# Routing in a mixture-of-experts kernel: a slot table built by one-hot products, rows gathered per expert tile, results added to the output by accumulating scatters

## The chip, the cores and the metric

The kernel runs on one core of a Trainium2 chip. The metric is the device time of one execution in microseconds (us), median of several runs. TensorE is written PE, VectorE DVE, ScalarE ACT, GpSimd POOL, SyncE SP.

## The reference

A graph layer over 6250 nodes of 256 features: a graph convolution plus a linear-attention block, both added to x, and then a mixture-of-experts feed-forward layer. Only the last one is touched by the change. Cut to it, with `x1` for what the first part gives:

```python
xt = layernorm(x1)                                  # 6250 x 256
probs = softmax(xt @ Wr + br)                       # 8 experts
top_p, top_idx = top_k(probs, 2)
weights = top_p / top_p.sum(-1)
xn = layernorm(xt)
h = gelu((xn * ln_g[e] + ln_b[e]) @ W1[e] + b1[e])  # 256 -> 1024, exact gelu
y = h @ W2[e] + b2[e]                               # 1024 -> 256
out = x1 + sum over the 2 chosen e of weights * y
```

## The kernel before, in words

Tokens lie in 49 tiles of 128 (`NT`), one token in each partition; `acc` in SBUF holds `x1`. The kernel is a row of blocks; in each, every engine has its own program, they meet by semaphores, and a barrier stands between two blocks.

The first block (`b1`, until about 1660 us) does the graph part and the attention. POOL gathers rows by indirect DMA there, a 128x256 tile each (L478).

The second block (`b4`) routes. DVE, PE and ACT make the logits of all tiles. DVE then picks the two best experts, counts, and places the 98 x 128 (token, choice) pairs (`ACOLS` = 98) into slots sorted by expert, each expert's range rounded up to 256 slots. `pos`, as integers in `idx`, says in which slot a pair lies. There are 56 tiles of 256 slots (`ETILES`). ACT writes the doubly normalised rows `z3` of a token tile, four tiles in turn (L1399), and POOL scatters each tile twice, once per choice, into `xs_d` in DRAM (`send`, L1516). SP loads the owners of the tiles and the weights of the first two.

The third block (`b5`) runs the experts, one tile of 256 slots after the other. For tile t, SP loads rows of `xs_d` into `xs` (two buffers), and two 1 MB weight matrices into `E1` and `E2` (two buffers each). PE's order is: `up(t)` (48 products, into eight column blocks of 128), `turn(t+1)` (4 transposes of the next tile's rows), `down(t)` (48 products). ACT's order is: `gelus(t)`, `scale(t+1)` (L1673), `upper_w2(t+1)` (L1691). DVE's order is: `split_w(t+1)` (a CAST and a TENSOR_TENSOR of 128x2048), `split_h(t)`, `split_x(t+1)`, `lower_w2(t+1)` (a TENSOR_TENSOR of 128x2048), `take(t)` (adds the bias to PE's result, L1719). Each operand of a product is split in a high and a low part, three products for one. SP stores the result to `ys_d`.

The fourth block (`b6`) goes over the 49 token tiles: POOL gathers the two result rows of each token from `ys_d` (L1809), DVE multiplies them with the gates `wgt` and adds them to `acc` (L1830, L1831), SP stores the tile (L1848).

The loads of a later tile are released as follows: `ahead(t)` on SP waits until DVE has split the previous `E1` before it loads that of t+2, and for `take(t)` before it loads the small vectors.

Of the kernel before, what the change touches and what calls it, by code (L numbers as in the profile page):

```python
# [161 lines left out]
def gps_layer(nc, w, out, NODES, EDGES):  # L162
# [36 lines left out]
    xs_d = dram("xs_d", (ETILES * TILE_TOKENS, C))  # L199
    ys_d = dram("ys_d", (ETILES * TILE_TOKENS, C))  # L200

    outer = ExitStack()
    with outer:
# [29 lines left out]
        with c1:  # L233
# [121 lines left out]
            xs_zero = sem("xs_zero")  # L355
# [127 lines left out]
            def _(sp):  # L483
# [66 lines left out]
                for n in range(2, PAIRS + 1):  # L550
                    load_pair(n)
                    sp.dma_start(xs_d[(n - 2) * 4 * P:(n - 1) * 4 * P, :].rearrange("(t p) c -> p t c", p=P),
                                 zrow[:].unsqueeze(1).broadcast_to([P, 4, C])).then_inc(xs_zero, 16)
                for n in range(PAIRS - 1, ETILES // 2):
                    sp.dma_start(xs_d[n * 4 * P:(n + 1) * 4 * P, :].rearrange("(t p) c -> p t c", p=P),
                                 zrow[:].unsqueeze(1).broadcast_to([P, 4, C])).then_inc(xs_zero, 16)
                sp.wait_ge(xs_zero, 16 * (ETILES // 2))
# [687 lines left out]
        idx = sb("idx", [P, NT, 2], I32)  # L1245
# [5 lines left out]
        part_mem = sb("part", [P, SPLIT])  # L1251
# [28 lines left out]
        with c4:  # L1280
# [17 lines left out]
            z3 = sb("z3", [P, 4, C])  # L1298
            ring = sb("ring", [P, 2, 4], I32)
# [15 lines left out]
            placed = sem("placed")  # L1315
            z3_ready = sem("z3_ready")
            ring_ready = sem("ring_ready")
            sent = [sem(f"sent{n}") for n in range(4)]
# [6 lines left out]
            def _(sp):  # L1325
                sp.wait_ge(owners, 1)
# [4 lines left out]
                for t in range(2):  # L1331
                    e = expert_of(t)
                    load_up(sp, e, t, ahead)
                    load_vectors(sp, e, t, ahead)
                    load_down(sp, e, t, ahead)
                sp.wait_ge(ahead, 8 * 16)

            @block.tensor
            def _(pe):
# [32 lines left out]
                pe.matmul(bank[2][:, EXPERTS:2 * EXPERTS], ones[:], counts[:], start=True, stop=True).then_inc(summed, 1)  # L1372

            @block.scalar
            def _(a):
# [13 lines left out]
                turn_u(NT - 1, 0)  # L1389
                a.wait_ge(diff_ready, 1)  # L1390
                a.activation(second[:], second[:], ACT.Exp).then_inc(exp_ready, 1)

                a.wait_ge(norms_ready, 1)

                def rows(i, c):

                    n = 4 * i + c
                    at_least(a, sent[c], i * 32)
                    a.activation(z3[:, c], tile_of(n), ACT.Identity,  # L1399
                                 bias=var[:, bass.ds(n, 1)], scale=rstd2[:, bass.ds(n, 1)]).then_inc(z3_ready, 1)  # L1400

                for c in range(4):
                    rows(0, c)
                with a.Fori(1, LH) as i:
                    for c in range(4):
                        rows(i, c)
                rows(LH, 0)

            @block.vector
            def _(v):  # L1410
# [81 lines left out]
                link(v.tensor_copy(idx[:].rearrange("p n a -> p a n"), pos[:].rearrange("p (a n) -> p a n", a=2)))  # L1492
                v.sem_inc(placed, 1)

                v.wait_ge(exp_ready, 1)
                link(v.tensor_scalar(first[:], second[:], 1.0, None, ALU.add))
                link(v.reciprocal(wgt[:, 0, :], first[:]))
                link(v.tensor_tensor(wgt[:, 1, :], wgt[:, 0, :], second[:], ALU.mult))

            @block.gpsimd  # L1500
            def _(pool):
                def send(i, s, tiles=2):
                    for c in range(2 * s, 2 * s + tiles):
                        at_least(pool, sent[c], i * 32)
                    pool.sem_inc(hold, 1)
                    n = 4 * i + 2 * s
                    pool.tensor_copy(ring[:, s, 0:2 * tiles], idx[:, bass.ds(n, tiles), :].rearrange("p n a -> p (n a)"))\
                        .then_inc(ring_ready, 1)
                    pool.wait_ge(ring_ready, 2 * i + s + 1)
                    pool.sem_inc(hold, 1)  # L1510
                    for c in range(tiles):
                        pool.wait_ge(z3_ready, n + c + 1)
                        pool.sem_inc(hold, 1)
                        for j in range(2):
                            at = 2 * c + j
                            pool.indirect_dma_start(  # L1516
                                out=xs_d, out_offset=bass.IndirectOffsetOnAxis(ap=ring[:, s, at:at + 1], axis=0),
                                in_=z3[:, 2 * s + c, :], in_offset=None).then_inc(sent[2 * s + c], 16)

                pool.wait_ge(placed, 1)  # L1520
                for s in range(2):
                    send(0, s)
                with pool.Fori(1, LH) as i:
                    for s in range(2):
                        send(i, s)
                send(LH, 0, 1)
                for c in range(4):
                    pool.wait_ge(sent[c], 32 * (LH + (c == 0)))

# [3 lines left out]
        with c5:  # L1533
            sb, ps, sem = tools(c5, "b5")
            xs = sb("xs", [P, 2, 2, C])
            xeT = sb("xeT", [P, KC, TILE_TOKENS])


# [39 lines left out]
            def _(sp):  # L1578
# [20 lines left out]
                for t in range(2):  # L1599
                    load_rows(t, t)  # L1600
# [183 lines left out]
        with c6:  # L1784
# [12 lines left out]
            def _(pool):  # L1797
# [16 lines left out]
                for s in range(2):  # L1814
                    fetch(0, s)
# [91 lines left out]
```

## Time and profile before

| | |
|---|---|
| median of 3 runs | 2748.71 us (2745.82 to 2750.19) |
| the profiled execution's own time | 2754.29 us |
| its span, first to last instruction | 2752.5 us |
| PE busy | 1979.7 us, 72% |
| DVE busy | 1822.0 us, 66% |
| POOL busy | 1117.6 us, 41% |
| ACT busy | 740.5 us, 27% |
| mean granted clock of PE | 0.839 |

The span is the profiled execution from its first to its last instruction; 1.8 us of its time lie outside. The shares are means over blocks with different limits: PE is all but full in the expert block and idle in the last one. The rows below are times from the span's start.

### The profile page before, as it was taken

What the parts mean: (1) busy time and instruction counts of PE and PEld (TensorE: products, weight loads), DVE (VectorE), ACT (ScalarE), POOL (GpSimd) and SP (SyncE); (2) the same over time, 40 slices, a digit from 0 to 9 for tenths busy, and PEclk for the clock granted to TensorE, in tenths of its full rate; (3) what the DMA queues carried; (4) which work ended last, traced back from release to release, by engine and by line L of the source; (5) the groups of instructions that cost most, each with busy time, mean ns of one, the idle gap of its engine ahead of it and who ended that gap; (6) DMA issues with size and microseconds to landing.
All of it is one profiled execution on the core that took longest, in us unless ns stands there. A gap on an engine that the chain in (4) does not pass through costs nothing. (4 is left out here: it accounts for less than half of the span.)

```text
span 2752.5 us, 38616 instructions
## 1 busy us (share of the span) xinstructions
PE 1979.7 (72%) x10860; PEld 1693.4 (62%) x10860; DVE 1822.0 (66%) x3670; ACT 740.5 (27%) x1503; POOL 1117.6 (41%) x1154
## 2 busy tenths in 40 slices
PE   4655577777666888888888887200999999999700
PEld 2543344444455777777777777200999999999700
DVE  9677466666675666656666666500899999999633
ACT  1432000000111111111111112121666666666400
POOL 0000677777673666666666660165000000000176
PEclk9777799999777999999988995555999999999955
DMA  5232355555663344434444430222676777767444
GB/s 167 100 109 85 108 160 154 156 155 154 187 191 113 119 128 124 125 117 126 127 136 123 141 99 0 80 96 76 203 236 231 227 234 235 239 227 229 139 136 125
DMA packets 287915, 407.41 MB, mean 148 GB/s; under 512 B 40152, under 2 KB 238301, under 8 KB 287806
## 3 DMA queue, kind: packets, MB, share of 16 engines
q1 hardware_dynamic: 231044, 260.06, 28.7%
q0 software_dynamic: 52000, 142.02, 17.8%
q10 hardware_dynamic: 4762, 4.06, 0.5%
q8 instruction: 46, 0.75, 0.1%
q14 instruction: 63, 0.52, 0.1%
HBM read 318.39 MB, written 87.63 MB: 148 GB/s over the span
## 5 line engine op out<-in xcount | busy, mean ns | idle before, releaser
L478 POOL DMA_INDIRECT b_arena<-gt_d,b_idx x880 | 905.4, 1029 | 458.0 <-issue 236.6
L711 DVE TENSOR_TENSOR g_acc<-g_acc,b_bank 128x256 f32 x880 | 368.3, 419 | 414.0 <-PE b_bank L1127 300.6
L1127 PE MATMUL b_bank<-b_arena,b_hot 128*128 128x256 f32 x1760 | 473.6, 413 | 144.4 <-DVE g_acc L711 128.1
L1127 PEld LDWEIGHTS b_bank<-b_arena,b_hot 128*128 128x128 f32 x1760 | 350.7, 205 | 234.3 <-issue 96.3
L1630 PE MATMUL b_bank<-r_part 128*128 128x256 f32 x2688 | 332.9, 284 | 2.4 <-DVE r_part L1722 2.4
L1630 PEld LDWEIGHTS b_bank<-r_part 128*128 128x128 f32 x2688 | 327.2, 189 | 2.8 <-issue 2.8
L1802 POOL COPY b_ring<-r_idx 128x4 int32 (+2 forms) x25 | 6.3, 254 | 684.8 <-PEq L1784 684.7
L1683 ACT ACTIVATE b_hT<-b_bank,w_vec 128x256 f32<-128x256 f32 x448 | 214.7, 479 | 227.1 <-PE b_bank L1630 218.6
L1644 PE MATMUL b_bank<-b_w_hi,r_part 128*128 128x256 f32 x896 | 255.6, 285 | 0.0
L1644 PE MATMUL b_bank<-b_w_lo,r_part 128*128 128x256 f32 x896 | 250.5, 280 | 0.0
L1644 PE MATMUL b_bank<-b_w_hi,b_h_lo 128*128 128x256 f32 x896 | 250.1, 279 | 0.0
L1098 PE MATMUL b_bank<-b_RA,b_groups 128*128 128x512 f32 (+1 forms) x392 | 180.5, 618 | 73.3 <-DVEq L727 73.3
L1209 PE MATMUL b_bank<-b_groups,b_W1f 128*128 128x256 f32 (+1 forms) x800 | 193.7, 399 | 0.5 <-ACT b_groups L956 0.5
L1098 PEld LDWEIGHTS b_bank<-b_RA,b_groups 128*128 128x128 f32 x392 | 89.0, 237 | 160.8 <-issue 155.1
L1209 PEld LDWEIGHTS b_bank<-b_groups,b_W1f 128*128 128x128 f32 x800 | 160.4, 207 | 24.1 <-ACT b_groups L956 0.9
L1220 PE MATMUL b_bank<-b_W,b_groups 128*128 128x256 f32 x784 | 174.3, 380 | 1.3 <-DVEq L815 0.4
L1725 DVE CAST r_part<-w_E 128x2048 fp32r<-128x2048 f32 x56 | 68.4, 1222 | 160.9 <-PEq L1280 157.0
L1644 PEld LDWEIGHTS b_bank<-b_w_lo,r_part 128*128 128x128 f32 x896 | 169.5, 189 | 0.0
L1644 PEld LDWEIGHTS b_bank<-b_w_hi,b_h_lo 128*128 128x128 f32 x896 | 168.3, 188 | 0.0
L1644 PEld LDWEIGHTS b_bank<-b_w_hi,r_part 128*128 128x128 f32 x896 | 167.9, 187 | 0.1
L1220 PEld LDWEIGHTS b_bank<-b_W,b_groups 128*128 128x128 f32 x784 | 147.7, 190 | 25.7 <-issue 6.2
L1617 PE MATMUL b_bank<-g_ident,b_xs 128*128 128x128 f32 x224 | 34.0, 275 | 171.0 <-DMA b_xs<-xs_d 171.0
(281 smaller groups left out, 2964.3 us busy)
## 6 DMA issues: line engine op xcount, KB each, us to landing
w_E<-in_ffn_W SPq DMA_DIRECT2D x112, 1024.0 KB, 7.8
xs_d<-b_zrow SPq DMA_DIRECT2D x28, 512.0 KB, 5.7
b_xs<-xs_d SPq DMA_DIRECT2D x56, 256.0 KB, 3.5
ys_d<-b_ys SPq DMA_DIRECT2D x56, 256.0 KB, 3.2
b_arena<-gt_d,b_idx POOLq DMA_INDIRECT x880, 2.8
w_b2e<-in_ffn_b SPq DMA_DIRECT2D x56, 128.0 KB, 3.0
g_acc<-in_x SPq DMA_DIRECT2D x7, 896.0 KB, 16.4
xn_d<-b_groups SPq DMA_DIRECT2D x49, 128.0 KB, 1.8
```

Source lines behind the costliest of these rows:

```text
L478: pool.indirect_dma_start(out=rows[:, i % RING], out_offset=None, in_=gt_d, in_offset=bass.IndirectOffsetOnAxis(ap=idx_s[:, i:i + 1], axis ...
L711: v.tensor_tensor(tile, tile, item_bank(i), ALU.add).then_inc(added, 1)
L1098: mm = pe.matmul(bank[o][:, 0:hi - lo], xTq[:, n % 4, k * P:k * P + P], RA[:, k, lo:hi], start=(k == 0), stop=(k == KC - 1))
L1127: pe.matmul(item_bank(i), hot[:, i // UNIT % 2, i % UNIT], rows[:, i % RING], start=True, stop=True).then_inc(summed, 1)
L1209: mm = pe.matmul(up_bank(n, j)[:, 0:N], W1f[:, k, j * P:j * P + P], z2T[:, k, 0:N], start=(k == 0), stop=(k == KC - 1))
L1220: mm = pe.matmul(bank[4][:, t * C:t * C + C], hT[:, j, t * P:t * P + P], W2[:, j, :], start=(j == 0), stop=(j == HB - 1))
L1617: mm = pe.transpose(bank[0][:, k * C + j * P:k * C + j * P + P], xs[:, h, j, k * P:k * P + P], ident[:])
L1630: mm = pe.matmul(bank[1 + j % 4][:, 0:TILE_TOKENS], wp[:, s, k, j * P:j * P + P].bitcast(F32R), xp_[:, s, k, :].bitcast(F32R), start=(k == ...
L1644: mm = pe.matmul(bank[5 + n][:, 0:C], hp[:, j, n * P:n * P + P].bitcast(F32R), wp[:, s, j, :].bitcast(F32R), start=(j == 0 and m == 0), st ...
L1683: a.activation(to, bank[1 + j % 4][:, 0:TILE_TOKENS], ACT.Gelu, bias=vec[:, s, 2 * KC + j:2 * KC + j + 1]).then_inc(done, 1)
L1725: ch.link(v.tensor_copy(hi.bitcast(F32R), x))
L1802: pool.tensor_copy(ring[:, s, 0:2 * tiles], idx[:, bass.ds(n, tiles), :].rearrange("p n a -> p (n a)"))\
```

## The change

- The block `b6`, the arrays `xs_d`, `ys_d`, `idx` and the zeroing of `xs_d` go.
- In `b4`, ACT writes all 49 tiles of `z3` into SBUF and SP stores them to `z3_d` by token, in 7 groups of 7 tiles. SP also stores `acc` to `out` and the gates to `wgt_d`.
- The table "which pair lies in slot s" is made by products. DVE expands 7 of the 98 columns at a time: `hot_low` is the one-hot of the slot's lower 7 bits (128 columns), `hot_high` that of its upper bits (112 columns) times the pair's number. PE sums `hot_low` transposed times `hot_high` over all 98 columns in one bank. Twelve small operations on 128x112 turn that into `slot_row` (row of the token) and `slot_wgt` (place of the gate). Empty slots point at a spare row of zeros.
- In `b5`, POOL gathers the rows of tile t+2 from `z3_d`, and their gates from `wgt_d`. ACT multiplies the tile's result by the gates (`weigh`, two ACTIVATE of 128x256), and POOL adds it to `out` by an accumulating indirect DMA, two of them for a tile, each waiting until the one before has landed, as two slots can hold the same token.

```diff
 @block.vector        # b4
-                v.sem_inc(placed, 1)
+                def expand(g):
+                    c, s = slice(g * COLS, g * COLS + COLS), g % 2
+                    at_least(v, slot_mm, g - 1)
+                    over = lambda a, n: a[:, c].unsqueeze(2).broadcast_to([P, COLS, n])
+                    ch.tick(v.tensor_tensor(hot_high[:, s], over(slot_high, HALVES),
+                                            node_ids[:, 0:HALVES].unsqueeze(1).broadcast_to([P, COLS, HALVES]), ALU.is_equal))
+                    link(v.tensor_tensor(hot_low[:, s], over(slot_low, P),
+                                         node_ids.unsqueeze(1).broadcast_to([P, COLS, P]), ALU.is_equal), running=1)
+                    link(v.tensor_tensor(hot_high[:, s], hot_high[:, s], over(entry, HALVES), ALU.mult))
+                    v.sem_inc(hot_ready, 1)
...
 @block.gpsimd        # b4
-                            pool.indirect_dma_start(
-                                out=xs_d, out_offset=bass.IndirectOffsetOnAxis(ap=ring[:, s, at:at + 1], axis=0),
-                                in_=z3[:, 2 * s + c, :], in_offset=None).then_inc(sent[2 * s + c], 16)
...
+                pool.wait_ge(slots_ready, 1)
+                pool.wait_ge(z3_out, 16 * (NT // 7))
...
 @block.sync          # b4
+                for g in range(NT // 7):
+                    sp.dma_start(groups_of(out)[g], acc[:, 7 * g:7 * g + 7]).then_inc(x1_out, 16)
+                for g in range(3):
+                    store_z3(g)
                 sp.wait_ge(owners, 1)
...
+                sp.wait_ge(wgt_ready, 1)
+                sp.dma_start(wgt_d.rearrange("(p n) a -> p (n a)", p=P), wgt[:].rearrange("p a n -> p (a n)")).then_inc(wgt_out, 16)
+                for g in range(3, NT // 7):
+                    store_z3(g)
...
 @block.gpsimd        # b5
+                def fetch_rows(t):
+                    pool.wait_ge(xsT_mm, t - 1)
...
+                            out=xs[:, t % 2, n, :], out_offset=None, in_=z3_d,
...
+                def send(t, n):
+                    pool.wait_ge(y_weighed, 2 * t + n + 1)
+                    at_least(pool, y_sent, 16 * (2 * t + n))
+                    pool.sem_inc(hold, 1)
+                    pool.indirect_dma_start(
+                        out=out, out_offset=bass.IndirectOffsetOnAxis(ap=slot_row[:, 2 * t + n:2 * t + n + 1], axis=0),
+                        in_=yw[:, t % 2, n, :], in_offset=None, compute_op=ALU.add).then_inc(y_sent, 16)
+
+                for t in range(ETILES):
+                    if t + 2 < ETILES:
+                        fetch_rows(t + 2)
+                    for n in range(2):
+                        send(t, n)
+                        if t + 2 < ETILES:
+                            fetch_weights(t + 2, n)
...
 @block.tensor        # b5
-                    pe.wait_ge(xs_in[h], (i + s // 2) * 16 + 16)
+                    at_least(pe, xs_in[h], (i + s // 2) * 32)
...
 @block.scalar        # b5
+                def weigh(i, s):
+                    t = 2 * i + s
+                    at_least(a, ws_in[s], i * 32)
+                    at_least(a, y_sent, 32 * (t - 1))
+                    for n in range(2):
+                        a.wait_ge(y_half, 2 * t + n + 1)
+                        a.activation(yw[:, s, n, :], ys[:, s, n, :], ACT.Identity, scale=ws[:, s, n:n + 1]).then_inc(y_weighed, 1)
+
+                def lap(i, first=False):
                     for s in range(2):
                         gelus(i, s)
                         scale(i, s + 1)
                         upper_w2(i, s + 1)
+                        if s:
+                            weigh(i, 0)
+                        elif not first:
+                            weigh(i - 1, 1)
...
 @block.vector        # b5, take
-                    at_least(v, y_out[s], i * 16)
+                    at_least(v, y_weighed, 2 * t - 2)
...
-        c6 = ExitStack()
```

ACT's order in the loop of the expert block, at the place where it goes from one tile to the next (`b_xeT` is `scale`, `b_w_hi` is `upper_w2`, `b_yw` is `weigh`, `b_hT` the next tile's `gelus`; minus is before, plus is now):

```order
-L1691 ACTIVATE b_w_hi<-w_E 128x2048 [waits b5_w2_split,b5_y_mm]
-L1679 ISA
+L1775 ACTIVATE b_w_hi<-w_E 128x2048 [waits b5_w2_split,b5_y_mm]
+L56 ISA
+L56 ISA [waits b5_ws_in1]
+L1782 ISA [waits b5_y_sent]
+L1783 ACTIVATE b_yw<-b_ys,r_ws 128x256 [waits b5_y_half]
+L1782 REGISTER_ALU
+L1783 ACTIVATE b_yw<-b_ys,r_ws 128x256 [waits b5_y_half]
+L1763 ISA
 L56 ISA [waits b5_up_mm]
```

The two `weigh` instructions, which belong to the tile two before the one that has just been scaled, stand behind `upper_w2`.

POOL's order in the expert block, where it had no instruction before; it is the pattern of one tile, 56 times (`r_xs<-z_d` is a gather of rows, `out<-b_yw` an accumulating scatter, `r_ws<-wgt_d` a gather of gates):

```order
473 L1665 DMA r_xs<-z_d,r_slot_row 128x256 [waits b5_xsT_mm]
474 L1665 DMA r_xs<-z_d,r_slot_row 128x256
475 L1680 DMA out<-b_yw,r_slot_row 6400x256 [waits b5_y_weighed,b5_y_sent]
476 L1671 DMA r_ws<-wgt_d,r_slot_wgt 128x1
477 L1680 DMA out<-b_yw,r_slot_row 6400x256 [waits b5_y_weighed,b5_y_sent]
478 L1671 DMA r_ws<-wgt_d,r_slot_wgt 128x1
479 L1665 DMA r_xs<-z_d,r_slot_row 128x256 [waits b5_xsT_mm]
```

The gather of the rows of a tile stands behind both scatters of an earlier tile on the same queue.

## Rows read from the trace of the kernel before

**Rows 1.** Three stages, all engines: stretch, length, busy PE, PEld, DVE, ACT, POOL, clock, DMA share, GB/s

```profile
1768.00:1918.00 150.00, 0.00 (x0) 0.00 (x0) 1.29 (x5) 26.97 (x45) 100.35 (x123) 0.50 0.32 115
...
1927.00:2600.00 673.00, 665.69 (x5600) 665.06 (x5600) 606.98 (x728) 428.88 (x841) 0.00 (x0) 0.99 0.67 223
2600.00:2753.00 153.00, 0.00 (x0) 0.00 (x0) 47.54 (x98) 0.00 (x0) 100.12 (x123) 0.51 0.44 127
```

**Rows 2.** Timeline of PE, expert block: start, us, engine, line, operation, count

```profile
2213.23 0.60 PE L1617 MATMUL b_bank<-g_ident,b_xs 128*128 128x128 f32 x4
...
2225.07 0.60 PE L1617 MATMUL b_bank<-g_ident,b_xs 128*128 128x128 f32 x4
```

**Rows 3.** Timeline of ACT, DVE and SP in the same tile

```profile
2214.92 1.91 ACT L1691 ACTIVATE b_w_hi<-w_E 128x2048 fp32r<-128x2048 f32 x1
...
2216.94 2.29 DVE L1722 TENSOR_TENSOR b_w_lo<-w_E,b_w_hi 128x2048 fp32r<-128x2048 f32 x1 [0.74 <-ACT b_w_hi L1691]
2219.15 0.79 DVE L1719 TENSOR_TENSOR b_ys<-b_bank,w_b2e 128x256 f32<-128x256 f32 x2
2220.10 1.23 DVE L1725 CAST r_part<-w_E 128x2048 fp32r<-128x2048 f32 x1 [0.15 <-issue]
2221.36 2.29 DVE L1722 TENSOR_TENSOR r_part<-w_E,r_part 128x2048 fp32r<-128x2048 f32 x1
...
2223.11 0.37 SPq L1269 DMA_DIRECT2D w_E<-in_ffn_W  x1
```

**Rows 4.** Timeline, end of routing and start of the expert block

```profile
1768.30 0.21 DVE L1492 CAST r_idx<-b_pos 128x98 int32<-128x98 f32 x1
...
1915.65 0.97 POOL L1516 DMA_INDIRECT xs_d<-b_z,b_ring  x1 [0.30 <-issue]
1926.54 5.22 SPq L1581 DMA_DIRECT2D b_xs<-xs_d  x3
...
1933.56 7.24 PE L1630 MATMUL b_bank<-r_part 128*128 128x256 f32 x48 [2.39 <-DVE r_part L1722]
```

**Rows 5.** Timeline, end of the expert block, and last DVE operation

```profile
2598.63 0.38 SPq L1585 DMA_DIRECT2D ys_d<-b_ys  x1
...
2746.66 0.48 DVE L1831 SCALAR_TENSOR_TENSOR b_o<-b_y,r_wgt,b_o 128x256 f32<-128x256 f32 x1
```

**Rows 6.** Groups by line, from 1620 us: ACT's row operation (busy us, mean ns)

```profile
L1399 ACT ACTIVATE b_z<-g_acc,g_var,g_rstd 128x256 f32 x44 | 26.4, 599 | 119.6 <-DMA xs_d<-b_z,b_ring 119.6
```

**Rows 7.** Landing times of L1516 from 1772 to 1792 us

```profile
L1516 POOL DMA_INDIRECT xs_d<-b_z,b_ring x14: 967/972/981, 1771.3 to 1791.4; - x14
...
DMA to landing us min/median/max: 2.4/5.8/7.6
```

**Rows 8.** Landing times of all gathers of the first block, L478

```profile
L478 POOL DMA_INDIRECT b_arena<-gt_d,b_idx x880: 940/946/2792, 294.8 to 1646.5; - x176
...
DMA to landing us min/median/max: 2.7/2.8/7.0
```

**Rows 9.** Timeline 1765 to 1800 us: weight loads, a scatter, its release

```profile
1772.23 0.40 SPq L1269 DMA_DIRECT2D w_E<-in_ffn_W  x1
...
1773.82 0.97 POOL L1516 DMA_INDIRECT xs_d<-b_z,b_ring  x1 [0.30 <-issue]
...
1781.64 0.60 ACT L1399 ACTIVATE b_z<-g_acc,g_var,g_rstd 128x256 f32 x1 [7.07 <-DMA xs_d<-b_z,b_ring]
```

**Rows 10.** Timeline, first block: two POOL gathers and the DVE operation beside each

```profile
1584.38 1.22 DVE L696 TENSOR_TENSOR b_hot<-b_low,g_iota_b 128x1024 f32<-128x1024 f32 x1
...
1585.24 1.17 POOL L478 DMA_INDIRECT b_arena<-gt_d,b_idx  x1 [0.30 <-issue]
...
1595.98 1.22 DVE L696 TENSOR_TENSOR b_hot<-b_low,g_iota_b 128x1024 f32<-128x1024 f32 x1
1596.17 1.84 POOL L478 DMA_INDIRECT b_arena<-gt_d,b_idx  x1 [0.30 <-issue]
```

**Rows 11.** The page's DMA issues: KB each, median us to landing

```profile
w_E<-in_ffn_W SPq DMA_DIRECT2D x112, 1024.0 KB, 7.8
```

## What the change will do: the prediction on record

> **What bounds the kernel now.** I read the busy time by stage first, then the timeline of one expert tile, then the two ends of the expert block. In the stages [rows 1] the reader is to see three limits. From 1768 to 1918 us POOL alone works (100.35 of 150 us busy, in 98 scatters one behind another); PE and DVE stand. From 1927 to 2600 PE is busy 665.69 of 673 us at granted clock 0.99, with DVE close behind (606.98) and the DMA engines at 0.67. From 2600 to the end POOL is again what the rest waits for (98 gathers), while DVE has 47.54 of 153 us to do. PE's transposes of two successive tiles are 11.84 us apart [rows 2]: that is the period of a tile, and 56 of them are the expert block.
>
> **What goes: the end.** SP issues its last store of the experts at 2598.63 [rows 5], and the span ends at 2752.5, so 153.9 us follow it. In their place come the last scatters. The gates of tile 54 are applied when its successor's `gelus` are through, some 5 us before that store; the four scatters of tiles 54 and 55 then follow one another. At 3.6 us each (below) the last has landed about 10.5 us after 2598.63, and the last instructions of the span follow in about 3 us, as they do after the last result of before (2746.66 + 0.48, a store of some 2.3 us, then 3.1) [rows 5]. 153.9 - 13.6 = 140 us saved.
>
> **What goes: the routing.** DVE has the places at 1768.5 [rows 4]. Before, the last scatter was issued at 1915.65, landed 2.4 us later, SP's first load of the next block came at 1926.54, 8.5 us after that, and products at 1933.56 [rows 4]. Now: five more small operations, 0.25 us apart (1.3 us). Then 14 expansions of two operations of 784 elements and one of 896. A two-input operation of 1024 elements took 1.22 us [rows 10]; in proportion 0.93 + 1.07 + 0.93, and 0.2 for the links: 3.15, times 14 is 44 us. PE's 7 products of each lie beside the next expansion; 2 us for the last. Gates 0.9, twelve small operations 3.0: the table stands at 1768.5 + 1.3 + 44 + 0.9 + 2 + 3 = 1819.7. Eight gathers 1.27 us apart (0.97 and 0.30 of issue, as [rows 4]) and a landing: 1831.4. The barrier 8.5, `split_w` 3.5 and `split_x` 1.1 with the rows already there: products at 1844.6, 89 us sooner. The stores of `acc` and `z3` cost nothing here: ACT's 49 rows at 0.60 us [rows 6] are 29 us from about 1747, over by 1776, and the 12.8 MB of stores and 4.3 MB of weights have the 120 idle microseconds of DMA before 1820; at the 223 GB/s of the expert block [rows 1] the part after 1758 (about 8.5 MB) would need 38 us, until about 1800. If that cover were gone, each late microsecond would be one of the 89. Bounds: expansions at 2.6 or 4.0 us make it 97 or 77. The zero stores of `xs_d` that go from the first block lay under its other work; I give them nothing (a few us of gain at best).
>
> Without more, the sum would be 2754.3 (the profiled execution's own time) - 140 - 89 = 2525.
>
> **What is added: a ring through four engines.** The rows of tile k+1 can be gathered only after both scatters of tile k-2, since they stand behind them on POOL; those wait for `weigh(k-2)`, which on ACT stands behind `scale(k)` and `upper_w2(k)`; and those wait for the transposes of the rows of tile k. So from "rows of k landed" to "rows of k+1 landed" there is one closed chain, and the tile period is the longer of it and 11.84 us. Step by step:
> - Transposes, `scale`, `upper_w2`: from 2213.23 to 2214.92 + 1.91 = 2216.83 [rows 2, 3], 3.6 us. Half of `weigh` 0.6 [rows 6], reaction of POOL 0.2: the first scatter can start at 4.4.
> - At that moment DVE is in `lower_w2(k)`: a TENSOR_TENSOR of 2.29 us that starts right after `upper_w2` (2216.94) [rows 3] and so ends at 6.0. In the first block a gather that starts while such an operation runs takes longer by just the rest of it: 1585.24 + 1.17 = 1586.41 and 1584.38 + 1.22 = 1585.60 are 0.81 apart; 1596.17 + 1.84 = 1598.01 and 1597.20 again 0.81 [rows 10]. So POOL is held until 6.0: 1.6 us.
> - The scatter lands after L0. A plain one took 2.4 us alone, 5.8 in the middle and 7.6 at most beside weight loads [rows 7]. An accumulating one is in no row. It cannot be quicker than a plain one, as it must read besides; a gather's 2.8 [rows 8] plus a scatter's 2.4 is 5.2. I take 3.6, nearer the plain one, as the reading and writing of many rows overlap, and keep 2.4 to 7.6.
> - Then, 0.1 later, on POOL one behind another: second scatter, gates, rows, and the second half of the rows is issued: 3 x 1.27 = 3.8. For the other holds by DVE: of its operations in a tile, one more of 2.29, one of 1.23, five of 0.69 and three of 0.42 use SBUF on both sides (the first two in [rows 3]); a start at a random moment of an 18.5 us period waits half the sum of their squares over it, 0.26 us; four starts, 1.0 us.
> - The rows land after L1: 2.8 us alone, 7.0 at most [rows 8]. Whether it is alone depends on the 2 MB of weights. SP issues them when `split_w` is through, behind `take`; that is 9.9 us after the transposes (2213.23 to 2223.11) [rows 2, 3], and each takes 7.8 us [rows 11]. The last gather is issued at about 14: in the middle of it. A scatter issued 1.6 us after a weight load waited 7.8 us (1773.82 to 1781.64) [rows 9]. I take 4.3, the middle between 2.8 and 5.8, as half of the load is then through.
> - Sum: 4.4 + 1.6 + 3.6 + 0.1 + 3.8 + 1.0 + 4.3 + 0.1 = 18.9 us.
>
> Of this hold the Trainium skill (SBUF — State Buffer, "Who interferes with whom") says that a DVE instruction with two SBUF inputs contends with a GpSimd one that reads SBUF, and that copies in the two-port mode shut GpSimd out fully. The trace agrees on the first by the 0.81 us above; no row of this kernel shows the second.
>
> ACT itself has room (428.88 of 673 us [rows 1], and 56 x 1.2 more), DVE gets no new work in this block. PE would then wait some 7 us in each period. Its products would be slower after such a wait (the first 48 took 7.24 us [rows 4], against some 5.6 later, half of 11.84 less the transposes), but that lies within the 7 us.
>
> The ring closes for k = 2 to 54, 53 times: 53 x (18.9 - 11.84) = 374 us. 2525 + 374 = 2899; the median of before is 5.6 us under its profiled execution, so 2893 us, 5.3% slower.
>
> **The rivals.**
> - *The ring is shorter and the change wins.* The break-even is 229 / 53 = 4.3 us above 11.84: a ring of 16.2 us. With the scatter at 2.4, the rows at 2.8 and no hold by DVE it is 4.4 + 2.4 + 0.1 + 3.8 + 2.8 + 0.1 = 13.6: 2525 + 53 x 1.8 - 6 = 2612 us. With the holds of 2.6 us it is 16.2, just break-even, near 2749. For it speaks that most landings in the first block are 2.8 [rows 8]; against it that an idle DMA system and a free DVE are needed in each tile, and the DMA share is 0.67 [rows 1]. Chance 0.2. The Trainium skill (DMA: Bandwidth & Descriptors, "Anatomy of one DMA") gives 2.0 us and bytes over 436 GB/s, 2.3 us for 128 KB, and would put both landings there, about 2700 us as an estimate with the holds halved; the trace agrees for transfers that are alone (2.4 and 2.8) and not beside weight loads (5.8).
> - *The ring hides wholly under PE,* as POOL runs far ahead: 2525 - 6 = 2519 us. It would need a gather that does not stand behind the scatters of the tile before; the order of POOL's queue speaks against it. Chance 0.02.
> - *The accumulating scatter is dear.* At 7.6 us instead of 3.6 the ring is 22.9 and the time 3105 us; with rows at 7.0 too, 25.6 and 3250. For it: nothing in the trace has this kind, and it must read each row before it writes. Chance 0.15.
> - *The forecast,* a ring of 16.3 to 22 us, 2755 to 3057 us: chance 0.63.
>
> **How the numbers follow.** About 0.2% is what a measurement of this kernel can tell from no change. Faster: 0.2. Same: 0.02 (the ring would have to meet 16.2 within 0.1). Slower: 0.78. The range leaves out the lower half of the first rival and the upper half of the third: a ring of 14.9 to 22.4, 2680 to 3080 us. The forecast's own range is 2755 to 3057.
>
> **What the profile will show.** Transposes in the expert block 17 to 20 us apart instead of 11.84, each waiting on the DMA of the rows; PE busy about 60% there. POOL's instructions of 0.95 us stretched to 1.5 to 2.5 where DVE works, the first scatter of a tile ending about 0.8 us after `lower_w2`. Expert products from about 1845. Nothing of the last block. The forecast is wrong if the transposes are not held by the rows, if the accumulating scatter lands in under 3 us and the gathers beside the weights in 2.8, or if the table takes much more than 50 us.

## The result, and the profile after

The changed kernel took 2975.72 us (median of 4 runs, 2968.59 to 2978.64) against 2749.45 us for the kernel before on the same chip: a ratio of 1.0822, 95% interval 1.0799 to 1.0844, 8.2% slower. The forecast was 2893 us, 83 us below, with a range of 2680 to 3080.

These rows are from the page of the changed kernel: the busy time of the engines over the whole span, then the two groups that speak of the ring.

```profile
PE 2120.1 (71%) x11056; PEld 1823.3 (61%) x11056; DVE 1847.1 (62%) x3630; ACT 780.6 (26%) x1615; POOL 1456.8 (49%) x1246
...
L1680 POOL DMA_INDIRECT out<-b_yw,r_slot_row x112 | 296.5, 2647 | 544.0 <-ACT b_yw L1783 462.1
...
L1701 PE MATMUL b_bank<-g_ident,r_xs 128*128 128x128 f32 x224 | 61.2, 427 | 362.3 <-DMA r_xs<-z_d,r_slot_row 345.9
```

PE's transposes waited 345.9 us for gathered rows, and POOL's scatters waited 462.1 us for ACT's multiplication by the gates: two links of one closed chain, each waiting for the other. The stretch of the experts (columns as in [rows 1]) shows the same from above:

```profile
1826.00:2960.00 1134.00, 783.95 (x5597) 773.12 (x5598) 637.22 (x727) 472.90 (x952) 529.43 (x325) 0.83 0.47 132
```

No engine is busy more than 69% of it (783.95 of 1134), and the DMA engines less than half on average (how unevenly is shown below). Before, PE was busy 99% of this block at granted clock 0.99 [rows 1].

**The routing** went faster than forecast. This is the timeline from the first expansion to the first products; it answers to [rows 4]:

```profile
1764.78 0.97 DVE L1541 TENSOR_TENSOR b_hot_high<-b_slot_high,g_iota_b 128x784 f32<-128x784 f32 x1
...
1807.20 0.97 DVE L1545 TENSOR_TENSOR b_hot_high<-b_hot_high,b_entry 128x784 f32<-128x784 f32 x1
...
1813.01 0.22 DVE L1571 CAST r_slot_row<-b_held 128x112 int32<-128x112 f32 x1
1814.11 0.96 POOL L1584 DMA_INDIRECT r_xs<-z_d,r_slot_row  x1 [158.19 <-DVEq L1572]
...
1822.87 0.94 POOL L1590 DMA_INDIRECT r_ws<-wgt_d,r_slot_wgt  x1 [0.30 <-issue]
...
1826.48 1.09 PE L1701 MATMUL b_bank<-g_ident,r_xs 128*128 128x128 f32 x4 [16.38 <-PEq L1281]
...
1831.24 3.11 PE L1714 MATMUL b_bank<-b_part 128*128 128x256 f32 x13 [3.67 <-DVE b_part L1821]
```

The expansions took 43.4 us, the table stood at 1813.2, and products began at 1831.24, 102.3 us before those of the old kernel (1933.56).

**One tile of the expert block**, on all engines, the products left out:

```profile
2302.09 1.11 PE L1701 MATMUL b_bank<-g_ident,r_xs 128*128 128x128 f32 x4 [6.55 <-DMA r_xs<-z_d,r_slot_row]
...
2304.28 1.91 ACT L1775 ACTIVATE b_w_hi<-w_E 128x2048 fp32r<-128x2048 f32 x1
...
2306.09 0.90 ACT L1783 ACTIVATE b_yw<-b_ys,r_ws 128x256 f32<-128x256 f32 x2
...
2306.31 2.29 DVE L1821 TENSOR_TENSOR b_w_lo<-w_E,b_w_hi 128x2048 fp32r<-128x2048 f32 x1 [0.73 <-ACT b_w_hi L1775]
...
2307.45 2.62 POOL L1680 DMA_INDIRECT out<-b_yw,r_slot_row  x1 [8.48 <-ACT b_yw L1783]
...
2310.25 0.43 DVE L1818 TENSOR_TENSOR b_ys<-b_bank,w_b2e 128x256 f32<-128x256 f32 x1 [1.31 <-PE b_bank L1728]
2310.38 1.70 POOL L1671 DMA_INDIRECT r_ws<-wgt_d,r_slot_wgt  x1 [0.30 <-issue]
2310.73 1.23 DVE L1824 CAST b_part<-w_E 128x2048 fp32r<-128x2048 f32 x1
2310.84 0.35 SPq L1276 DMA_DIRECT2D w_vec<-in_ffn_vec  x1
...
2311.99 2.29 DVE L1821 TENSOR_TENSOR b_part<-w_E,b_part 128x2048 fp32r<-128x2048 f32 x1
...
2312.63 0.38 SPq L1270 DMA_DIRECT2D w_E<-in_ffn_W  x1
2313.12 0.41 SPq L1273 DMA_DIRECT2D w_E<-in_ffn_W  x1
2313.17 2.57 POOL L1680 DMA_INDIRECT out<-b_yw,r_slot_row  x1 [1.09 <-issue]
...
2317.34 0.95 POOL L1665 DMA_INDIRECT r_xs<-z_d,r_slot_row  x1 [0.30 <-issue]
2318.60 0.94 POOL L1665 DMA_INDIRECT r_xs<-z_d,r_slot_row  x1 [0.30 <-issue]
...
2323.01 1.11 PE L1701 MATMUL b_bank<-g_ident,r_xs 128*128 128x128 f32 x4 [7.04 <-DMA r_xs<-z_d,r_slot_row]
```

Read it as a circle: rows landed, transposes, ACT, first scatter, second scatter, two gathers, rows landed. The transposes of tile 2 start at 1850.64 and those of tile 55 at 2941.36: 53 periods of 20.58 us, where [rows 2] had 11.84. The first scatter ends at 2310.07, 1.47 us after the subtraction beside it (2306.31 + 2.29); the second at 2315.74, 1.46 us after the next one. From 1900 us on, 102 scatters begin beside such a subtraction, and each of them ends 1.45 to 1.48 us behind it. The gates' gather is held too: 1.70 us beside the copy of 128x2048, against 0.98 free.

**The end** has no last block. VectorE's last operation is at 2960.63, the last scatter is issued at 2970.38, and the span ends at 2975.7. POOL's rows there show an accumulating scatter that nothing holds:

```profile
2961.24 1.55 POOL L1680 DMA_INDIRECT out<-b_yw,r_slot_row  x1 [3.06 <-DMA out<-b_yw,r_slot_row]
2965.86 1.54 POOL L1680 DMA_INDIRECT out<-b_yw,r_slot_row  x1 [3.07 <-DMA out<-b_yw,r_slot_row]
2970.38 1.53 POOL L1680 DMA_INDIRECT out<-b_yw,r_slot_row  x1 [2.98 <-issue]
```

From one to the next it is 4.6 us, 1.53 of it POOL's own time, where a plain scatter needed 0.97 [rows 7]. The Trainium skill (Collectives: The Full Stack, "The bandwidth ceiling") says of the reducing DMA of a collective that it reads two operands and needs a read descriptor for each. The trace agrees in direction, with 1.53 against 0.97; that the second descriptor is the cause no run here shows.

### The profile page after: what moved, and what is told of

Its sections match the earlier page's. It is cut to its first block and busy times, and to the rows that moved or that the text cites. A ratio compares the mean times of both kernels' runs of the same rounds, so it can differ in the third digit from the quotient of the medians.

```text
span 2975.7 us, 38283 instructions
## 1 busy us (share of the span) xinstructions
PE 2120.1 (71%) x11056; PEld 1823.3 (61%) x11056; DVE 1847.1 (62%) x3630; ACT 780.6 (26%) x1615; POOL 1456.8 (49%) x1246
## 3 DMA queue, kind: packets, MB, share of 16 engines
q0 software_dynamic: 67680, 145.76, 18.9%
## 5 line engine op out<-in xcount | busy, mean ns | idle before, releaser
L1680 POOL DMA_INDIRECT out<-b_yw,r_slot_row x112 | 296.5, 2647 | 544.0 <-ACT b_yw L1783 462.1
L1714 PE MATMUL b_bank<-b_part 128*128 128x256 f32 x2688 | 333.2, 284 | 3.7 <-DVE b_part L1821 3.7
L1714 PEld LDWEIGHTS b_bank<-b_part 128*128 128x128 f32 x2688 | 328.2, 193 | 4.0 <-issue 4.0
L1701 PE MATMUL b_bank<-g_ident,r_xs 128*128 128x128 f32 x224 | 61.2, 427 | 362.3 <-DMA r_xs<-z_d,r_slot_row 345.9
L1728 PE MATMUL b_bank<-b_w_hi,b_part 128*128 128x256 f32 x896 | 300.3, 335 | 0.0
L1728 PE MATMUL b_bank<-b_w_lo,b_part 128*128 128x256 f32 x896 | 288.1, 322 | 0.0
L1728 PEld LDWEIGHTS b_bank<-b_w_hi,b_part 128*128 128x128 f32 x896 | 215.4, 240 | 0.0
L1728 PEld LDWEIGHTS b_bank<-b_w_hi,b_h_lo 128*128 128x128 f32 x896 | 212.5, 237 | 0.0
L1728 PEld LDWEIGHTS b_bank<-b_w_lo,b_part 128*128 128x128 f32 x896 | 210.4, 235 | 0.0
L1757 ACT ACTIVATE b_xeT<-b_bank,w_vec 128x256 f32<-128x256 f32 x112 | 57.2, 560 | 447.1 <-PE b_bank L1701 447.1
```

Of the source, the lines that this page charges most:

```text
L1680: pool.indirect_dma_start(out=out, out_offset=bass.IndirectOffsetOnAxis(ap=slot_row[:, 2 * t + n:2 * t + n + 1], axis=0), in_=yw[:, t % 2, ...
L1701: mm = pe.transpose(bank[0][:, k * C + j * P:k * C + j * P + P], xs[:, h, j, k * P:k * P + P], ident[:])
L1714: mm = pe.matmul(bank[1 + j % 4][:, 0:TILE_TOKENS], wp[:, s, k, j * P:j * P + P].bitcast(F32R), xp_[:, s, k, :].bitcast(F32R), start=(k == ...
L1728: mm = pe.matmul(bank[5 + n][:, 0:C], hp[:, j, n * P:n * P + P].bitcast(F32R), wp[:, s, j, :].bitcast(F32R), start=(j == 0 and m == 0), st ...
L1757: a.activation(xeT[:, k, :], bank[0][:, k * C:k * C + TILE_TOKENS], ACT.Identity, bias=vec[:, h, KC + k:KC + k + 1], scale=vec[:, h, k:k + ...
```

## The experiments

The theory going in: the ring sets the period. Its rival: something with a fixed throughput does (the accumulating scatters, or DMA as a whole). Each experiment is an edit of the changed kernel.

**e1, the rows ahead of the scatters.** The gathers of tile t+3 stand before the scatters of tile t, which opens the ring by one tile.

```diff
+                fetch_rows(2)
                 for t in range(ETILES):
-                    if t + 2 < ETILES:
-                        fetch_rows(t + 2)
+                    if t + 3 < ETILES:
+                        fetch_rows(t + 3)
```

> The changed kernel with one difference: POOL issues the gather of tile t+3's rows ahead of the two scatters of tile t (before: that of t+2 ahead, t+3 behind). Same work, same waits. Theory A (a ring: rows of k+1 stand behind the scatters of k-2, which wait for the transposes of k): the ring now spans two tiles and no longer binds. What is left is POOL's own sequence for a tile, from the first scatter to the end of the second row gather, 12.3 us in the changed kernel's trace and 0.3 of issue: transposes 12.6 to 13.5 us apart instead of 20.58, 2976 - 53 x 7.5 = about 2578 us (2550 to 2610), faster than both kernels. Theory B (POOL or the DMA engines are too slow for this traffic, whatever the order): the load of a tile is the same, so 20 us remain and about 2970 us.

Measured: 2710.49 us (6 runs), ratio to the kernel before 0.9863 (0.9834 to 0.9893). The ring was the loss: two lines moved give back 265 us, and the kernel is now 1.4% faster than the one before. But it is 130 us above the forecast. POOL's groups from 1900 to 2600 us (busy us, mean ns | idle before) say why:

```profile
L1680 POOL DMA_INDIRECT out<-b_yw,r_slot_row x89 | 183.4, 2061 | 185.5 <-issue 185.5
...
L1671 POOL DMA_INDIRECT r_ws<-wgt_d,r_slot_wgt x90 | 145.1, 1613 | 27.4 <-issue 26.5 <-ACT b_yw L1784 0.9
L1665 POOL DMA_INDIRECT r_xs<-z_d,r_slot_row x90 | 133.9, 1488 | 27.4 <-issue 21.6 <-ACT b_yw L1784 4.9 <-DMA out<-b_yw,r_slot_row 0.9
```

Busy and idle add to 702.7 of 700 us, and the idle time before gathers is the 0.30 us of each start. So POOL goes from one call to the next and stops only ahead of scatters: in 44.7 tiles of 15.7 us it is busy 10.3 us, starts for 1.8, and waits 3.6. What it waits for is either ACT or the scatter before.

**e8 tells these apart**: e1 with `weigh` ahead of `scale` and `upper_w2` on ACT, the edit that is shown at e3.

> e1_rows_first with the multiplication by the gates ahead of the scaling and of the upper half of w2. Theory (GpSimd's queue bounds e1_rows_first, it never waits for the multiplication there but only for a scatter's landing): no change, 2710 us (2690 to 2725). Rival (the ring through the turn still bounds it, as in the changed kernel, where the same edit gave 220 us): 1.9 us a tile and more less, 2610 us or below.

Measured: 2704.58 us, ratio 0.9861 (0.9816 to 0.9905), the same as e1. POOL does not wait for ACT there, so it waits for the landing of the scatter before.

**e5, the second scatter without its wait for the first.** A tile is one expert's, so its two halves never hold one token; only the spare row of empty slots is shared. Each half gets a block of spare rows.

```diff
-                    at_least(pool, y_sent, 16 * (2 * t + n))
+                    at_least(pool, y_sent, 32 * t)
...
-            spare = sb("spare", [P, 1])
+            spare = sb("spare", [P, HALVES // 2, 2])
```

> GpSimd's order stays; the second scatter of a tile no longer waits for the landing of the first (a tile belongs to one expert, so its two halves never hold one token; the empty slots of the two halves get a block of spare rows each, which is one more short operation on VectorE in the routing block and one more row block cleared). Two theories of the step from first to second scatter, 5.71 us of the ring of 20.58. (A) The landing is what the second one waits for: without it the step is the first one's 2.63 us, the gates' gather 1.4 and two starts of 0.3, about 4.4, so 53 x 1.3 = 70 us less: 2900 us (2880 to 2915). (B) Beside the landing, the subtraction of w_lo on VectorE (2.29 us, it ends 5 us or so into the ring's sends) holds the second scatter until about 1.47 us after its own end in any case: the second scatter then starts earlier and ends at the same time, and the time is 2960 us (2945 to 2975).

Measured: 2968.04 us, ratio 1.0801 (1.0774 to 1.0828). That is (B)'s time, but not (B)'s reason. The second scatter did start 1.1 us earlier (table below), its hold stayed the same length, and the gathers went out 0.9 us earlier. The rows then landed 0.9 us later. Something behind the gathers takes back what is gained ahead of them.

**e6, both edits,** e1's order and e5's wait.

> e1_rows_first and the missing wait of e5_no_inner_wait together. In e1_rows_first GpSimd issued six gathers and scatters a tile in 15.6 us: 10.2 us busy (holds included), 1.2 us of starts and 4.1 us waiting for a scatter's landing. Theory: GpSimd's own queue bounds that kernel, and without the 4.1 us it takes 11.4 us a tile, below the 11.84 that the products took before: the products bound it again, with some clock lost: 2560 us (2530 to 2620). Rival: the waits go to another place (the first scatter of the next tile waits for the second one's landing, 5 to 9 us), little is gained: 2660 to 2710.

Measured: 2517.10 us (2513.60 to 2520.35), ratio 0.9154 (0.9133 to 0.9175): 8.5% faster than the kernel before. The same edit that was worth 8 us in the changed order, where the intervals of the two kernels overlap, is worth 193 after e1. The theory's range of 2530 to 2620 was missed on the good side: it had allowed for a lost clock, and none was lost. Its windows row and POOL's groups, both from 1900 to 2400 us:

```profile
1900.00:2400.00 500.00, 497.70 (x4158) 496.44 (x4158) 464.91 (x541) 350.03 (x704) 419.27 (x250) 1.00 0.80 230
```

```profile
L1682 POOL DMA_INDIRECT out<-b_yw,r_slot_row x83 | 168.3, 2028 | 30.1 <-issue 30.1
L1667 POOL DMA_INDIRECT r_xs<-z_d,r_slot_row x84 | 152.0, 1810 | 25.6 <-issue 12.8 <-ACT b_yw L1786 9.1 <-DMA out<-b_yw,r_slot_row 3.7
L1673 POOL DMA_INDIRECT r_ws<-wgt_d,r_slot_wgt x83 | 101.4, 1222 | 25.3 <-issue 25.3
```

PE is busy 497.70 of 500 us at granted clock 1.00: the products bound the block again. The transposes come 11.94 us apart, one tile like the next for 34 tiles in a row; later some tiles take up to 13.1, and the mean is 12.03. POOL has next to no slack left: 10.1 us of work (with the time that VectorE holds it) and 1.9 of starts are the whole of a tile.

**e7** adds e8's order on ACT to e6.

> e6_rows_first_no_inner with the multiplication by the gates (ACT) ahead of the scaling and of the upper half of w2, so that the scatters start about 1.9 to 3 us sooner after a turn. Theory: GpSimd's queue or the products bound it, and it is worth nothing there, since the multiplication only puts the scaling of the next tile 0.9 us later: within 15 us of e6_rows_first_no_inner, 2565 us (2530 to 2620). Rival: the time from turn to scatter still counts, 30 to 60 us less than e6_rows_first_no_inner.

Measured: 2514.36 us, ratio 0.9146 (0.9129 to 0.9164); its interval overlaps e6's almost wholly. It is within 15 us of e6, as the theory said, and below the range of 2530 to 2620 like e6. On a kernel that PE bounds, this order of ACT is worth nothing that these runs can tell.

**e3, `weigh` earlier on ACT, in the changed order on POOL.**

```diff
                         gelus(i, s)
-                        scale(i, s + 1)
-                        upper_w2(i, s + 1)
                         if s:
                             weigh(i, 0)
                         elif not first:
                             weigh(i - 1, 1)
+                        scale(i, s + 1)
+                        upper_w2(i, s + 1)
...
```

> The changed kernel with one difference: on ACT, weigh of tile k-2 stands directly behind the gelus of k-1, ahead of scale and upper_w2 of k. POOL's order is untouched. Theory A: the scatters of k-2 no longer wait for the rows of k; they wait for the up products of k-1, which follow the transposes of k-1 by 12 us. Ring over two tiles: 12 + 0.5 + 0.9 + 0.8 + 5.7 + 4.4 + 1.3 + 3.9 = 29.5, so 14.7 us a tile and 2976 - 53 x 5.9 = about 2663 us (2620 to 2720). Theory B: no change, about 2970 us.

Measured: 2755.98 us (10 runs), ratio 1.0027 (1.0009 to 1.0045). So 220 us of the loss hung on the place of one short operation on ACT; the forecast for this edit was 93 us too good. The tiles became uneven, 18.6 and 14.3 us apart in turn in these rows, 16.5 on average over the block:

```profile
2299.55 0.66 PE L1701 MATMUL b_bank<-g_ident,r_xs 128*128 128x128 f32 x4
...
2318.15 1.11 PE L1701 MATMUL b_bank<-g_ident,r_xs 128*128 128x128 f32 x4 [6.44 <-DMA r_xs<-z_d,r_slot_row]
...
2332.48 0.60 PE L1701 MATMUL b_bank<-g_ident,r_xs 128*128 128x128 f32 x4
```

The end of this section comes back to the long tiles; why long and short ones come in turn, these runs do not show.

**e2, the scatters without the addition** (they overwrite, so sums over a token's two experts are left out).

```diff
-                        in_=yw[:, t % 2, n, :], in_offset=None, compute_op=ALU.add)
+                        in_=yw[:, t % 2, n, :], in_offset=None)
```

> The changed kernel with the two scatters of a tile overwriting instead of adding, so the sum with x1 and over the two experts is left out. It prices the accumulation inside the ring. By the rows of plain scatters (0.97 us on POOL, 2.4 us to landing when alone) against 1.53 and about 4 us: the way from first to second scatter falls from 5.71 to about 4.2 (the gather of gates between them then sets it), the second one is 0.56 shorter: 18.5 us a tile, about 2866 us. If the accumulation were the main cost of the change (the third rival), it would fall to 14 us a tile or less, under 2630 us.

Measured: 2942.52 us, one run: 33 us less, where 110 were forecast. (The ten runs of e3 span 19 us, so single runs are read here by their steps, in the table below.) From first to second scatter 1.39 us went, and 1.06 came back in the landing of the rows. The addition is not the main cost of the change, for which under 2630 us were expected.

**e4, an eighth of the weights loaded** from the third tile on (the rest stays stale).

> The changed kernel with an eighth of each expert's two weight matrices loaded from the third tile on (the rest is stale, so the results are wrong); the number of loads, waits and all compute stay. It prices the traffic of the weights beside gathers and scatters. Theory A: only the two landings in the ring become shorter, the rows from 3.87 to about 2.9 us and the scatter by up to 1: 18.6 to 19.5 us a tile, about 2870 to 2920 us. Theory B in its DMA form (the engines' load sets the period): with some 1.8 of 2.6 MB a tile gone the period would fall towards 12 us, near 2520.

Measured: 2923.74 us, one run, at the upper edge of the theory's range (4 us above it) and 400 us above the rival's time: what DMA as a whole can carry does not set the period. The rows' median landing falls from 4.2 to 2.7 us (first fence the changed kernel, second e4; minimum, median, maximum of the rows' gathers), the turn comes 1.0 us sooner behind them, and the step between the scatters does not move.

```profile
DMA to landing us min/median/max: 2.7/4.2/7.6
```

```profile
DMA to landing us min/median/max: 2.6/2.7/5.2
```

**e9, short operations on VectorE,** so that nothing long holds POOL. The three long ones work on an eighth of the weights (the rest of their results is left stale); this is the edit of one of them.

```diff
-                    lower(E2[:, h], w2_hi[:, h], w2_lo[:, h], w2_split)
+                    k = slice(0, 1) if part else slice(None)
+                    lower(E2[:, h, k], w2_hi[:, h, k], w2_lo[:, h, k], w2_split)
```

> The changed kernel, but VectorE's three long operations of a tile (the copy and subtraction for w1's halves, the subtraction for w2's lower half, 128x2048 each) work on an eighth of the weights from the third tile on, so the low parts and w1's high part are stale there. Nothing of the ring waits for their results; they can only matter by holding GpSimd's gathers and scatters. Theory (they hold them: 1.1 us in the first scatter, 1.24 in the second, and the gates' 0.4 lies beside the wait for the landing): 2.3 us of 20.58 less a tile, 2853 us (2835 to 2870). Rival (the holds cost nothing, since the landing of a scatter is awaited in any case): 2960 to 2980.

Measured: 2966.25 us, one run. The time is the rival's, and yet the holds are real: the median scatter fell from 2.62 to 1.59 us, the last gather went out at 14.6 us instead of 16.7. All of it but 0.2 us came back between that gather and the next turn, 5.8 us instead of 3.8. These are the scatters of the changed kernel, then those of e9 (min/median/max in ns):

```profile
L1680 POOL DMA_INDIRECT out<-b_yw,r_slot_row x112: 1533/2619/3495, 1855.4 to 2970.4; - x112
L1680 POOL DMA_INDIRECT out<-b_yw,r_slot_row x112: 1534/1585/2525, 1856.2 to 2959.0; - x112
```

**e10** is e9 with e5's edit.

> e9_light_splits without the wait of the second scatter for the first one's landing (e5_no_inner_wait's edit). Theory: with the hold gone, the missing wait now pays: from the first to the second scatter 1.53 + 0.3 + 1.0 + 0.3 = 3.1 us where e9_light_splits has about 4.6, so 53 x 1.5 = 80 us less than that kernel: about 2775 us (2755 to 2800), where the same edit alone gave 8 us. Rival (the second landing behind the first is slower by as much, or the wait moves to the rows' landing): within 25 us of e9_light_splits.

Measured: 2905.33 us, one run: 61 us less than e9, between the two theories. About 10 of the 61 lie ahead of the experts: the first transposes come at 1817.28 instead of 1827.14. The step between scatters fell by 1.46 us as forecast, the landing gave 0.41 of it back.

By now the suspect was plain: the 2 MB of weights. **e11** is e9 with e4's light loads, **e12** is e10 with them.

> e9_light_splits and e4_light_loads together: short operations on VectorE and an eighth of the expert's weights loaded from the third tile on (the rest stale). In e9_light_splits the second gather of rows was issued 2.1 us sooner after the turn (14.6 us for 16.7), and the turn came 2.0 us later behind it (5.8 for 3.8). Theory: what was given back is the gather waiting behind the 2 MB of weights, whose loads are issued about 12 us after the turn; without them the landing is e4_light_loads' 2.85 us and both gains stand: 17.5 us a tile, 2966 - 53 x 2.96 = 2809 us (2785 to 2835). Rival (the rows wait for something else, such as the accumulating scatters' own writes ahead of them in the queue): 2920 or above.

> e11_light_splits_light_loads without the wait of the second scatter for the first one's landing. Theory: in e10_light_splits_no_inner the second gather of rows was issued 13.25 us after the turn; with a landing of 2.85 the ring is 16.1 us, 2905 - 53 x 3.4 = 2725 us (2700 to 2755). Rival (the gather has to wait for the second accumulating scatter, which now is still under way when it is issued): 2800 or above.

Measured: 2792.51 and 2705.46 us, one run each, both in the range that the theory gave. The rival of e11, that the rows wait for something other than the weights, is out. This is the rows' landing in e11; in e9 the median was 5.6.

```profile
DMA to landing us min/median/max: 2.6/2.7/5.1
```

The steps of the ring, as means over 44 to 50 tiles from about 1900 us on, worked out from the start times in the timelines of PE and POOL (us):

| | turn to 1st scatter | to 2nd scatter | to last rows' gather | to next turn | period |
|---|---|---|---|---|---|
| forecast | 4.4 | 5.3 | 4.8 | 4.4 | 18.9 |
| changed kernel | 5.37 | 5.67 | 5.69 | 3.84 | 20.58 |
| e5 no inner wait | 5.37 | 4.56 | 5.86 | 4.75 | 20.55 |
| e2 no addition | 5.38 | 4.28 | 5.50 | 4.90 | 20.05 |
| e9 short VectorE | 5.37 | 4.64 | 4.60 | 5.81 | 20.42 |
| e10 e9 and e5 | 5.36 | 3.18 | 4.71 | 6.22 | 19.47 |
| e4 light loads | 5.37 | 5.66 | 5.76 | 2.84 | 19.64 |
| e11 e9 and e4 | 4.99 | 4.66 | 4.57 | 2.88 | 17.10 |
| e12 e10 and e4 | 5.00 | 3.21 | 4.52 | 2.89 | 15.62 |

Read the column "to next turn" against the three before it. With the full weights, the earlier the last gather, the longer its landing; with light loads it is 2.9 us wherever it is issued. So there are two rings through the transposes, and they are nearly equal. One goes over POOL: 19.64 us when nothing disturbs the gathers (e4). The other goes over PE's `down` products, `take` on VectorE, and SP. The second half of `take` waits for PE (2310.25), SP loads the small vectors behind it (2310.84), and then asks for the weights, 10.5 and 11.0 us after the turn (2312.63 and 2313.12 against 2302.09). VectorE's long operations do not set this: in e9, without them, it is 10.8 and 11.3. The weights land a median 8.2 us later by the page of the changed kernel, and rows that are gathered behind them land when they are about through, 20 us after the turn. The packets in the traces show it: the last one of the weights ends a median 19.4 us after the turn in the changed kernel, 19.5 in e5, 19.3 in e2, 20.1 in e9 and 19.4 in e10, the last one of the rows 20.0, 19.9, 19.6, 19.9 and 19.0. The mean DMA share of 0.47 hides this. In the stretch in which the tile at 2302.09 waits for its successor's rows, it is 0.88 (columns as in [rows 1]):

```profile
2316.00:2323.00 7.00, 0.00 (x0) 0.00 (x0) 2.03 (x4) 0.47 (x1) 2.89 (x3) 0.76 0.88 286
```

Shortening only the first ring (e5, e2, e9) meets the second. Removing both (e11, e12) gives the sum of the steps.

The second ring also has a part in e1 and e3, which came out 130 and 93 us above their forecasts. In e1, from 1900 to 2600 us, 21 of some 45 transposes waited for rows, 120.5 us in all:

```profile
PE b_bank L1702 <- DMA r_xs<-z_d,r_slot_row: 120.5, 21, 7.9
```

In the long tile of e3 (2299.55 to 2318.15) the weights are asked for 8.8 and 9.3 us after the turn, the rows at 11.8 and 13.1, and the last packet of the weights ends at 18.0, just ahead of the turn at 18.6. How much of the two misses this path explains was not tested by itself.

## Why the prediction came out as it did

The sign and the first ring were right, the size was 83 us short, and a second ring of almost the same length was not in the forecast. Term by term, against the profiled run's 2977.5 us and the forecast's 2899 on the same footing (79 us to explain):

- **The end, 140 us.** As forecast there is no last block. But the last four scatters are 4.6 us apart, not 3.6: 4 us dearer.
- **The routing, 89 us.** It was 102.3, so 13 us better. The table stood at 1813.2 instead of 1819.7, 4.5 us of it because the block before ended earlier. The next block's first instruction came 3.6 us after the last gather was issued (1826.48 against 1822.87); I had taken over a landing and 8.5 us of barrier from the end of the scatters [rows 4]. The stores of `z3` and the loads were hidden, as forecast.
- **The ring, 18.9 us.** This is the step that failed in size: 20.58, so 53 x 1.68 = 89 us more. 89 + 4 - 13 = 80, which is the miss.

Inside the ring, by the table:

- *Turn to first scatter,* 5.37 for 4.4. ACT comes to `weigh` at 4.01, not 3.6, as the transposes behind each wait take 1.11 us a group for 0.60. The granted clock was 0.50 from 2302 to 2306 us, behind a wait of 6.55 us (the level of 1.2 GHz), and 1.00 from 2306 to 2310. In e11, where most groups take 0.65 us, ACT comes at 3.6. And POOL starts 1.36 us after the multiplication begins, where I had 0.8.
- *First to second scatter,* 5.67 for 5.3. Free of long holds it is 4.64 (e9), as at the end: 0.9 us more than my 3.6 for the landing and 0.1 behind it. The 3.6, though a guess, was close: the last four scatters land 3.7 to 3.8 us after their issue. The term that failed is the 0.1: from a landing to the next issue it is 0.8 us. The hold by the subtraction was 1.03 instead of 1.6, so two errors mostly cancel.
- *Second scatter to last gather,* 5.69 for 4.8. Free of holds it is 4.60 (e9): I had put 1.27 us for every issue from plain rows, but this one takes 1.58 and 0.30. The other holds were 1.09, forecast 1.0.
- *Last gather to turn,* 3.84 for 4.4. It was taken as a cost of its own, the middle of two rows, and that it came near was luck. It is the remainder of the weights' transfer, and that is why the sum stayed close to 20 whichever step was shortened.

Of the rivals, the short ring's 13.6 us did not occur: its idle DMA and free VectorE in each tile had to be made by e11, and even that gave 17.1. The dear scatter at 7.6 us did not occur either: unheld it is 4.6 from issue to issue. The ring that hides wholly was put at 2519 us and needed gathers that do not stand behind the scatters of the tile before. e6 is such a kernel, with one wait less, and it took 2517. The sum without the ring was sound, though part of so close a hit is luck: the routing gave some 13 us more than its 89, and the tiles, 12.03 us apart on average for 11.84, cost 10 more. The estimate of about 2700 us that ends the first rival does not come out of its own terms: with 2.3 us for both landings and half of 2.6 for the holds the ring is 14.3 us and the time about 2650.

Of what the profile was to show, PE was busy 69% of the block and not 60%, as the same products took 784 us instead of 666, at a mean granted clock of 0.83 for 0.99; and the first scatter ended 1.47 us behind `lower_w2`, not 0.8.

The prediction said of the Trainium skill (SBUF — State Buffer, "Who interferes with whom") that no row of the kernel before shows a copy shutting GpSimd out. Rows of the changed kernel show a gather held to the end of a copy: the gates' gather at 2310.38 ends at 2312.08, just behind the copy (2311.96), although it began before it. The others that begin up to 0.54 us ahead of a copy also end 0.11 to 0.13 us behind it; those that begin earlier than that take their unheld 0.98.

## What to carry to other kernels

When a gather for the next tile stands in the same queue behind the scatter of an earlier one, follow the chain from "rows landed" back to "rows landed" before believing any sum of saved work; here it cost 463 us (53 x 8.74) against a gain of some 240, and moving the gather ahead of the scatter, with one wait too many removed, turned +8.2% into -8.5%. Test a step of such a ring with its neighbours out of the way: e5's edit looked worthless (8 us) in the changed order and was worth 193 us once the rows were ahead. And if every shortened step comes back in the same place, look for a second ring through that place.

## What the runs showed of the hardware

- An indirect scatter with addition kept POOL 1.53 us unheld, against 0.96 for the same scatter without it (the least of e2's) and 0.97 for those of before; its landing took 3.5 us at the least (e4), and with a wait for each it went 4.6 us from issue to issue, some 0.8 of that behind the landing.
- A scatter or gather on POOL that starts beside a subtraction with both inputs in SBUF does nearly all its work after it: the scatter ended 1.47 us behind it, having 1.53 of its own. A copy of 128x2048 holds a gather too: 1.70 us for 0.98, with its end 0.12 us behind the copy's.
- Gathered rows of 128 KB landed in 2.7 us when alone and in 5.6 (median) when issued 2 to 4 us behind 2 MB of weights (e9). The mean DMA share of the block told nothing of it: it was 0.47 in the changed kernel, and 0.88 in the stretch of 7 us in which the rows were awaited.
